# One ring of seven PSUM banks for dense products and scores, and a second oT buffer, in a two-layer graph kernel

## The chip, the cores and the metric

The kernel runs on one NeuronCore of a Trainium2 chip. A core has a matrix engine (TensorE, PE in the profile, with its weight loads as PEld), VectorE (DVE), ScalarE (ACT), GpSimd (POOL) and a sync engine (SP), which here issues every DMA. The engines run side by side; each takes its own instructions in the order in which they were written, and they meet at semaphores. The metric is the device time of one execution in microseconds; lower is better.

## What is computed

The input is x, 128 graphs of 128 nodes with 512 features, and an integer adjacency `adj` of 128 by 128 for each graph. There are two layers, each with a residual and a layer norm:

```python
# layer 0, on x
output = x @ weight;  q = x @ wq;  k = x @ wk
alpha = max(q @ k.T, 0) * (adj != 0)
x = layernorm(x + softmax(alpha, axis=1) @ output)
# layer 1, 16 heads of 32 features
q, k, v = heads(x @ Wq + bq), heads(x @ Wk + bk), heads(x @ Wv + bv)
scores = where(adj == 0, -inf, q @ k.T / sqrt(32))
x = layernorm(x + (softmax(scores) @ v) @ Wo + bo)
```

## The kernel before

The 128 graphs are done in 32 groups of four. The unit of work is a step `(what, k, age)`: step `what`, part `k`, of the group that entered `age` passes ago. The table `PASS` holds some 200 such steps in one order; `schedule` repeats it for every pass, and each engine walks the whole list and issues what belongs to it. So one pass works on three groups at a time: layer 0 of the newest (age 0), layer 1 of the one before (age 1), and the last output products of the one before that (age 2). Weights and activations are split into a high and a low f16 part, so each dense product of 128x512 outputs is 12 matmuls (4 blocks, 3 combinations of parts).

The steps that matter here, by the engine that runs them:

- PE: `t`, `alpha`, `z`, `g` are the dense products of layer 0; `q`, `k`, `v` the projections of layer 1 and `fin` the output projection. These eight are the "front" jobs (`FRONT_JOBS`). They write the banks `front0` to `front2` in rotation. `S` (part 0 to 3, one graph each) computes the scores of all 16 heads into the four banks `s_bank`; `PV` (16 parts, four heads of a graph each) multiplies probabilities by values into `pv_bank`. That makes the eight PSUM banks.
- After a front job of the kinds `t`, `z`, `q`, `k`, `v`, ACT writes the high part to SBUF (`front_hi`, its semaphore is `f_hi`), then DVE the low part (`front_lo`, the line of `lo_part`, L532), and its semaphore `f_free` gives the bank back. For `z` this pair makes the operand `bT` of `g`: PE's first `g` waits until the low part of `z` 3 is written.
- DVE's `sm` (16 parts, four 128x128 blocks each, L633) reads a score bank, adds the mask and finds the row maxima; ACT's `exp` reads the result. `sm` 4k to 4k+3 belong to `S` k, and `S` k+1 may write the score banks only when they are done.
- `P` (ACT high part, DVE low part, L532) scales the exponentials; SP's `pT` transposes them by DMA for `PV`. `o` (DVE, L648) normalizes `pv_bank`; `o_parts` (ACT high part L524, POOL low part L692) splits it; SP's `oT` (L314) transposes it by DMA into `oT`, and PE's `fin` reads that.
- After `g` (DVE L612 to L617 adds the residual and takes the statistics; POOL L680 to L685 makes scale and shift), `norm0` (ACT L486), `y_parts` (ACT L495 and POOL L689) and `yT` (SP L301, a DMA) lead to `k` 0, the first projection of the next layer, which waits for all four `yT`.

There is one `oT` buffer: `oT` k may be issued only when `fin` k-1 has read the last one. The queries and keys `qk` have two buffers, `oT`, `x_sb` one. Near the end of a pass PE's order is `z` 0, `z` 1, `S` 2, `PV` 3, `z` 2, `z` 3, `fin` 3, `g` 0, `g` 1, `g` 2, `PV` 4 to 7, `g` 3, `fin` 0, `PV` 8, `S` 3, `fin` 1, `k` 0.

Of the kernel before, what the change touches and what calls it, by code (L numbers as in the profile page):

```python
# [73 lines left out]
def graph_layers(nc, x, adj, w0, wq0, wk0, wq, bq, wk, bk, wv, bv, wo, bo, out):  # L95
    groups = x.shape[0] // GB
    steps = schedule(groups)
    job_at = {step: n for n, step in enumerate(s for s in steps if s[0] in FRONT_JOBS)}
    hi_at = {step: n for n, step in enumerate(s for s in steps if s[0] in HI_JOBS)}
# [4 lines left out]
    with ExitStack() as ctx:  # L104
# [58 lines left out]
        fbank = [ps(f"front{i}") for i in range(3)]  # L163
        s_bank = [ps(f"s_bank{i}") for i in range(4)]
# [16 lines left out]
        x_loaded = sem("x_loaded")  # L181
# [90 lines left out]
        def _(sp):  # L272
# [8 lines left out]
            def step(what, k, g):  # L281
                if what == "load":
                    if g:
                        sp.wait_ge(f_free, jobs_done(g - 1, "g", GB - 1))
                    for b in range(GB):
                        sp.dma_start(x_sb[:, b, :], x_d[g][b, :, :]).then_inc(x_loaded, 16)
# [38 lines left out]
        def _(pe):  # L325
# [29 lines left out]
            def step(what, k, g):  # L355
                def bank_for():

                    wait(pe, f_free, jobs_done(g, what, k) - len(fbank))
# [9 lines left out]
                elif what == "alpha":  # L368
                    if k == 0:
                        pe.wait_ge(f_free, jobs_done(g, "t", KT - 1))  # L370
# [15 lines left out]
                elif what == "g":  # L386
                    if k == 0:
                        pe.wait_ge(f_free, jobs_done(g, "z", KT - 1))
# [19 lines left out]
                elif what == "S":  # L408
                    if k == 0:
                        for projected in ("q", "k"):  # L410
                            pe.wait_ge(f_free, jobs_done(g, projected, KT - 1))
                    wait(pe, sm_ready, count(g, STEPS, 4 * k))
                    tok = slice(k * P, (k + 1) * P)
                    for t in range(KT):
                        for n, (a, b) in enumerate([(HI, HI), (HI, LO), (LO, HI)]):
                            for r in range(4):
                                rows = slice(r * DH, (r + 1) * DH)
                                mm = pe.matmul(s_bank[r][:, t * P:(t + 1) * P], qk[rows, g % 2, 0, a, t, tok],  # L418
                                               qk[rows, g % 2, 1, b, t, tok], start=(n == 0), stop=(n == 2))
# [19 lines left out]

        @block.scalar  # L440
        def _(act):
# [13 lines left out]
            def step(what, k, g):  # L455
# [9 lines left out]
                if what == "x_parts":  # L465
                    if k == 0:
                        act.wait_ge(x_loaded, count(g, 16 * GB, 16 * GB))
                        if g:
                            act.wait_ge(f_full, jobs_done(g - 1, "z", KT - 1))
                    act.activation(x_p[:, k, HI, :], x_sb[:, k, :], ACT.Copy, scale=X_SCALE).then_inc(xhi_ready, 1)  # L470
# [257 lines left out]
```

## Time and profile before

| | |
|---|---|
| time of three runs | 2683.68, 2680.67, 2672.53 us; median 2680.67 |
| the profiled execution's span, from first to last instruction | 2680.8 us |
| mean granted clock of TensorE in it, as a share of full speed | 0.976 |
| PE busy | 2508.5 us (94%) |
| DVE busy | 2000.7 us (75%) |
| ACT busy | 1984.6 us (74%) |
| POOL busy | 768.8 us (29%) |
| chain of work that ended last, by engine | PE 77%, DMA 8%, POOL 5%, ACT 4%, DVE 3% |

The span of the profiled execution is within 0.2 us of the median, so sums made against one hold for the other. PE's busy share is close to the whole span, but the end of a matmul is modelled, and the share is no measure of what a pass could be: what a pass loses is read from PE's waits and from the granted clock.

### The profile page before, as it was taken

The numbers are of one execution on the slowest core, as the hardware profiler recorded it, in microseconds if no ns is written. First come the engines' busy times: TensorE is split into PE (matmuls) and PEld (weight loads), VectorE is DVE, ScalarE is ACT, GpSimd is POOL, SyncE is SP. The second block draws the span as 40 slices with busy tenths as digits, with TensorE's granted clock in tenths as the row PEclk, the third lists the DMA queues.
The fourth block names the chain that finished last, engine by engine and source line by source line (L and its number), as shares of the span: only waits on it lengthen the run. The fifth ranks groups of instructions, "written<-read, shape, count | busy, mean of one in ns | idle before, by whom it ended". The sixth has DMA issues, their size and how long they took to land.

```text
span 2680.8 us, 69281 instructions
## 1 busy us (share of the span) xinstructions
PE 2508.5 (94%) x24648; PEld 1332.0 (50%) x24648; DVE 2000.7 (75%) x7124; ACT 1984.6 (74%) x6286; POOL 768.8 (29%) x1416
## 2 busy tenths in 40 slices
PE   6899999999999999999999999999999999999995
PEld 3445555445555545555445555445555445555452
DVE  4577877787777777777777777777777777777775
ACT  3477777777777777777777777777777777777776
POOL 0123331233332233331233322333331233322332
PEclk8999999999999999999999999999999999999997
DMA  4266656666556676656665656675656675656655
GB/s 151 69 122 131 125 106 127 122 138 131 120 107 128 124 137 127 121 105 126 121 136 119 128 107 125 129 135 125 127 107 128 122 138 120 126 103 125 131 96 111
DMA packets 1023114, 326.74 MB, mean 122 GB/s; under 512 B 969904, under 2 KB 986288, under 8 KB 1022768
## 3 DMA queue, kind: packets, MB, share of 16 engines
q1 hardware_dynamic: 1022768, 322.32, 60.5%
q8 instruction: 194, 3.18, 0.5%
q14 instruction: 152, 1.25, 0.2%
HBM read 49.55 MB, written 33.55 MB: 31 GB/s over the span
## 4 chain that ended last, share of the span: by engine, by line
PE 77%; DMA 8%; POOL 5%; ACT 4%; DVE 3%; issue 2%; SPq 1%; ACTq 0%; POOLq 0%; DVEq 0%
PE front L329 69%; PE pv_bank L329 4%; DMA pT<-p_p 4%; DMA oT<-o_p 3%; PE s_bank L418 3%; ACT e L511 2%; POOL y_p L689 2%; POOL ln L683 1%; ACT p_p L519 1%; POOL ln L680 1%; ACT y_sb L486 1%; DMA yT<-y_p 1%; POOL o_p L692 1%; DVE p_p L532 0%; POOL ln L685 0%
## 5 line engine op out<-in xcount | busy, mean ns | idle before, releaser
L511 ACT ACTIVATE e<-sm,nmax 128x128 f32<-128x128 f32 x2048 | 789.9, 388 | 52.8 <-DVE nmax L633 51.1
L633 DVE CUSTOM_DVE_ANT_0 sm<-s_bank,maskb 128x128 f32<-128x128 f32 x2048 | 458.6, 286 | 41.7 <-PE s_bank L418 41.5
L329 PE MATMUL front<-W_O,oT 128*128 128x512 f16 x1536 | 388.1, 407 | 73.0 <-DMA oT<-o_p 73.0
L692 POOL TENSOR_TENSOR o_p<-o_sb,o_p 128x512 f16<-128x512 f32 x128 | 152.2, 1189 | 1006.1 <-ACT o_p L524 1006.1
L532 DVE SCALAR_TENSOR_TENSOR p_p<-e,p_p 128x512 f16<-128x512 f32 x512 | 368.2, 719 | 84.5 <-ACT p_p L519 80.9
L511 ACT ACTIVATION_READ_ACCUMULATOR e<-sm,nmax 128x1 f32 x2048 | 386.1, 189 | 0.0
L329 PE MATMUL front<-yT,W_K 128*128 128x512 f16 x1536 | 352.7, 383 | 17.5 <-DMA yT<-y_p 17.4
L462 ACT ACTIVATE qk<-front,bqk 128x512 f16<-128x512 f32 x256 | 174.1, 685 | 247.5 <-PE front L329 247.1
L329 PE MATMUL front<-xT,W_A 128*128 128x512 f16 x1536 | 344.0, 381 | 9.7 <-DMA xT<-x_p 9.7
L329 PE MATMUL front<-W_V,yT 128*128 128x512 f16 x1536 | 352.3, 379 | 0.0
L329 PE MATMUL front<-yT,W_Q 128*128 128x512 f16 x1536 | 352.3, 379 | 0.0
L621 DVE SCALAR_TENSOR_TENSOR qk<-front,bqk,qk 128x512 f16<-128x512 f32 x256 | 190.3, 748 | 209.7 <-ACT qk L462 209.5
L329 PE MATMUL front<-W,bT 128*128 128x512 f16 x1536 | 341.7, 379 | 3.2 <-DVE bT L532 3.2
L519 ACT ACTIVATE p_p<-e 128x512 f16<-128x512 f32 x512 | 319.6, 624 | 7.2
L701 POOL TENSOR_TENSOR yb<-y_sb,bo_all 128x512 f32<-128x512 f32 x128 | 162.0, 1276 | 504.8 <-DVE z_sb L657 504.8
L329 PEld LDWEIGHTS front<-W_O,oT 128*128 128x128 f16 x1536 | 151.8, 103 | 262.3 <-DMA oT<-o_p 79.3
L532 DVE SCALAR_TENSOR_TENSOR bT<-front,bT 128x512 f16<-128x512 f32 x256 | 176.6, 690 | 103.6 <-ACT bT L460 97.4
L329 PEld LDWEIGHTS front<-yT,W_K 128*128 128x128 f16 x1536 | 148.2, 99 | 200.4 <-DMA yT<-y_p 24.7
L329 PEld LDWEIGHTS pv_bank<-v_p,pT 128*128 128x128 f16 x6144 | 195.7, 96 | 92.3 <-DMA pT<-p_p 36.9
L329 PEld LDWEIGHTS front<-xT,W_A 128*128 128x128 f16 x1536 | 145.7, 98 | 181.9 <-issue 13.0
L329 PEld LDWEIGHTS front<-W,bT 128*128 128x128 f16 x1536 | 147.8, 98 | 176.9 <-DVE bT L532 3.5
L329 PE MATMUL pv_bank<-v_p,pT 128*128 128x32 f16 x6144 | 209.9, 177 | 26.6 <-DMA pT<-p_p 22.8
(90 smaller groups left out, 3245.1 us busy)
## 6 DMA issues: line engine op xcount, KB each, us to landing
x_sb<-in_x SPq DMA_DIRECT2D x128, 256.0 KB, 3.7
out_x<-z_sb SPq DMA_DIRECT2D x128, 256.0 KB, 2.5
adj_i<-in_adj SPq DMA_DIRECT2D x32, 256.0 KB, 5.0
pT<-p_p SPq DMA_TRANSPOSE x512, 3.2
xT<-x_p SPq DMA_TRANSPOSE x128, 2.7
yT<-y_p SPq DMA_TRANSPOSE x128, 2.7
oT<-o_p SPq DMA_TRANSPOSE x128, 3.2
y_sb<-in_L_gnn_wq SPq DMA_DIRECT2D x1, 1024.0 KB, 5.8
```

What stands on the lines that cost most here:

```text
L329: mm = pe.matmul(bank, left(a), right(b), start=(k == 0 and n == 0), stop=(k == of - 1 and n == 2))
L418: mm = pe.matmul(s_bank[r][:, t * P:(t + 1) * P], qk[rows, g % 2, 0, a, t, tok], qk[rows, g % 2, 1, b, t, tok], start=(n == 0), stop=(n == 2))
L462: i = act.activation(dst, src, ACT.Identity, bias=bias, scale=scale)
L486: act.activation(y_sb[:, k, :], y_sb[:, k, :], ACT.Identity, bias=ln0[:, k, 10:11], scale=ln0[:, k, 9:10]).then_inc(y_ready, 1)
L511: act.activation(e1[:, k % 2, h, :], sm[:, count(g, STEPS, k) % SM_BUFS, h, :], ACT.Exp, scale=-1.0, bias=nmax[:, count(g, STEPS, k) % SM_ ...
L519: act.activation(p_p[:, count(g, STEPS, k) % P_BUFS, HI, :], e1[:, k % 2, :, :].rearrange("p h m -> p (h m)"), ACT.Copy, scale=P1_SCALE).t ...
L532: return dve.scalar_tensor_tensor(out=dst, in0=src, scalar=scale, in1=hi, op0=ALU.mult, op1=ALU.subtract)
L621: dve.scalar_tensor_tensor(out=qk[:, g % 2, n, LO, k, :], in0=front_bank(g, what, k)[:, :], scalar=bqk[:, n, k:k + 1], in1=qk[:, g % 2, n, ...
L633: last = dve.tensor_tensor_reduce(out=sm[:, count(g, STEPS, k) % SM_BUFS, h, :], in0=s_bank[quad][:, h * P:(h + 1) * P], in1=maskb[:, n, : ...
L689: pool.tensor_tensor(y_p[:, k, LO, :], y_sb[:, k, :], y_p[:, k, HI, :], ALU.subtract).then_inc(ylo_ready, 1)
L692: pool.tensor_tensor(o_p[:, LO, :], o_sb[:, :], o_p[:, HI, :], ALU.subtract).then_inc(olo_ready, 1)
L701: pool.tensor_tensor(yb[:, k, :], y_sb[:, k, :], bo_all[:, :], ALU.add).then_inc(yb_ready, 1)
```

## The change

- The three `front` banks and the four `s_bank` become one ring of seven. A front job takes the next bank, an `S` the next four. The bank of a turn is free when its holder of seven turns before has been read: `f_free` for a front job, `sm_ready` for a score block (`ring_free`).
- The single table is replaced by one table for each engine. PE's, ACT's and POOL's orders are those of before. SP's is as well, except that the four loads of x and the load of `adj` are now five steps that stand at the same place, each load of x with a wait of its own.
- DVE's order changes: the `sm` of a score product follow each other right after it. `sm` 6 and 7 move ahead of `P` 2 and `t` 1; `sm` 8 to 11 move from behind `P` 6, `o` 1 and `g` 3 to a place right after the low part of `z` 1; `sm` 15 moves ahead of `P` 11.
- `oT` gets two buffers: `oT` k waits for `fin` k-2 instead of k-1.
- `qk` has one buffer instead of two; ACT's first `q` or `k` of a group then waits for the last `S` of the group before, which stands ahead of it in PE's order.
- `x_loaded` becomes four semaphores, and some waits are written with the number that DVE's own order gives (`freed`).

```diff
+RING = 7
+OT_BUFS = 2
-PASS = [
...
+DVE_ORDER = [
...
+    ("v", 3, 1), ("z", 0, 0), ("z", 1, 0), ("sm", 8, 1), ("sm", 9, 1), ("sm", 10, 1), ("sm", 11, 1), ("o", 0, 1),
+    ("P", 5, 1), ("z", 2, 0), ("z", 3, 0), ("P", 6, 1), ("P", 7, 1), ("fin", 3, 2), ("g", 0, 0), ("g", 1, 0),
...
-        fbank = [ps(f"front{i}") for i in range(3)]
-        s_bank = [ps(f"s_bank{i}") for i in range(4)]
+        ring = [ps(f"ring{i}") for i in range(RING)]
...
+                def ring_free(turns):
+                    for turn in range(turn_of[what, k, g], turn_of[what, k, g] + turns):
+                        if turn >= RING:
+                            held, n, of = holders[turn - RING]
+                            if held == "sm":
+                                pe.wait_ge(sm_ready, count(of, STEPS, n + 1))
+                            else:
+                                pe.wait_ge(f_free, freed(of, held, n))
...
-                    if k:
-                        sp.wait_ge(f_full, jobs_done(g, "fin", k - 1))
+                    if k >= OT_BUFS:
+                        sp.wait_ge(f_full, jobs_done(g, "fin", k - OT_BUFS))
...
-                    wait(pe, sm_ready, count(g, STEPS, 4 * k))
+                    ring_free(QUADS)
```

DVE, from the low parts of `z` 0 and 1 (`bT<-front`, twice) to the work after `z` 3, in the kernel before. `p_p` is `P`, `o_sb` is `o`, `sm,nmax` is one block of an `sm`, `z_sb` is `fin`:

```order
L532 SCALAR_TENSOR_TENSOR bT<-front,bT 128x512 x2
L644 RECIPROCAL einv<-esum 128x16
L648 SCALAR_TENSOR_TENSOR o_sb<-pv_bank,einv 128x512
L532 SCALAR_TENSOR_TENSOR p_p<-e,p_p 128x512
L532 SCALAR_TENSOR_TENSOR bT<-front,bT 128x512 x2
L532 SCALAR_TENSOR_TENSOR p_p<-e,p_p 128x512
L633 ISA sm,nmax<-s_bank,maskb 128x128
```

The same place in the changed kernel; 16 blocks of `sm` stand where the "..." is entered and left:

```order
L575 SCALAR_TENSOR_TENSOR bT<-ring,bT 128x512 x2
L678 ISA sm,nmax<-ring,maskb 128x128
L678 ISA nmax 128x1
...
L689 RECIPROCAL einv<-esum 128x16
L693 SCALAR_TENSOR_TENSOR o_sb<-pv_bank,einv 128x512
L575 SCALAR_TENSOR_TENSOR p_p<-e,p_p 128x512
L575 SCALAR_TENSOR_TENSOR bT<-ring,bT 128x512 x2
L575 SCALAR_TENSOR_TENSOR p_p<-e,p_p 128x512 x2
L702 SCALAR_TENSOR_TENSOR z_sb<-ring,yb 128x512
```

Four whole `sm` (8 to 11) now stand between the low part of `z` 1 and `o` 0, `P` 5 and the low parts of `z` 2 and 3; `sm` 8 no longer stands between `P` 6 and `P` 7.

PE, `z` 3, `fin` 3 and the first two `g`, with the semaphores that each waits for, in the kernel before:

```order
L329 MATMUL front<-p,x_p 128x128 [waits f_free]
L329 MATMUL front<-p,x_p 128x128 x11
L329 MATMUL front<-W_O,oT 128x512 [waits f_free,oT_turned]
L329 MATMUL front<-W_O,oT 128x512 x11
L329 MATMUL front<-W,bT 128x512 [waits f_free]
```

The same place in the changed kernel:

```order
L364 MATMUL ring<-p,x_p 128x128 [waits f_free]
L364 MATMUL ring<-p,x_p 128x128 x11
L364 MATMUL ring<-W_O,oT 128x512 [waits f_free,oT_turned]
L364 MATMUL ring<-W_O,oT 128x512 x11
L364 MATMUL ring<-W,bT 128x512 [waits sm_ready,f_free]
```

The order is the same. The first `g` still waits for the low part of `z` 3 (`f_free`), and takes a bank that `sm` 8 has read (`sm_ready`).

## Rows read from the trace of the kernel before

**Rows 1.** PE's waits: engine, line, releaser, us in total, times, longest

```profile
PE front L329 <- DMA oT<-o_p: 73.0, 36, 3.3
PE s_bank L418 <- DVE nmax L633: 18.3, 32, 0.7
```

**Rows 2.** PE's timeline, two passes: start, us, what, [idle before it, releaser]

```profile
479.00 0.85 PE L418 MATMUL s_bank<-qk 32*128 32x128 f16 x48 [0.56 <-DVE nmax L633]
481.32 2.76 PE L329 MATMUL front<-W_O,oT 128*128 128x512 f16 x12 [1.48 <-DMA oT<-o_p]
484.42 2.76 PE L329 MATMUL front<-yT,W_K 128*128 128x512 f16 x12 [0.34 <-DMA yT<-y_p]
...
560.71 2.76 PE L329 MATMUL front<-W_O,oT 128*128 128x512 f16 x12 [1.46 <-DMA oT<-o_p]
```

**Rows 3.** PE's timeline: the product fin 1 of an early and of a late pass

```profile
163.29 2.76 PE L329 MATMUL front<-W_O,oT 128*128 128x512 f16 x12 [1.79 <-DMA oT<-o_p]
...
2499.27 5.07 PE L329 MATMUL front<-W_O,oT 128*128 128x512 f16 x12 [3.30 <-DMA oT<-o_p]
```

**Rows 4.** Busy time by stretch: PE, PEld, DVE, ACT, POOL, granted clock, DMA share, GB/s

```profile
1122.00:1130.00 8.00, 5.33 (x17) 2.07 (x18) 6.86 (x30) 7.91 (x31) 2.63 (x5) 0.79 1.09 213
```

**Rows 5.** PE's timeline, another pass, from S 2 to the products g

```profile
1345.10 0.85 PE L418 MATMUL s_bank<-qk 32*128 32x128 f16 x48
...
1350.12 7.93 PE L329 MATMUL front<-W,bT 128*128 128x512 f16 x36
```

**Rows 6.** DVE's timeline, same pass: z 1, o 0, z 2 with 3, g 0, g 1

```profile
1345.83 0.69 DVE L532 SCALAR_TENSOR_TENSOR bT<-front,bT 128x512 f16<-128x512 f32 x1 [0.28 <-ACT bT L460]
1346.44 0.24 DVE L644 RECIPROCAL einv<-esum 128x16 f32<-128x16 f32 x1
...
1347.92 1.46 DVE L532 SCALAR_TENSOR_TENSOR bT<-front,bT 128x512 f16<-128x512 f32 x2
...
1353.56 0.67 DVE L612 SCALAR_TENSOR_TENSOR y_sb<-front,x_sb 128x512 f32<-128x512 f32 x1
...
1355.50 0.69 DVE L612 SCALAR_TENSOR_TENSOR y_sb<-front,x_sb 128x512 f32<-128x512 f32 x1 [0.33 <-PE front L329]
```

**Rows 7.** DVE's timeline, first of sm 0 to 3 and what follows them

```profile
1317.50 0.28 DVE L633 CUSTOM_DVE_ANT_0 sm<-s_bank,maskb 128x128 f32<-128x128 f32 x1
...
1320.88 0.69 DVE L532 SCALAR_TENSOR_TENSOR p_p<-e,p_p 128x512 f16<-128x512 f32 x1
```

**Rows 8.** ACT's timeline, same pass as Rows 5: o_parts 0, z 3, exp 7

```profile
1347.55 0.62 ACT L524 ACTIVATE o_p<-o_sb 128x512 f16<-128x512 f32 x1
1348.07 0.59 ACT L460 ACTIVATE bT<-front 128x512 f16<-128x512 f32 x1
...
1349.07 0.40 ACT L511 ACTIVATE e<-sm,nmax 128x128 f32<-128x128 f32 x1
```

**Rows 9.** POOL's timeline, same pass: g 1's shift and the last y_parts

```profile
1357.22 0.54 POOL L680 TENSOR_SCALAR ln<-ln 128x1 f32<-128x1 f32 x1 [0.20 <-DVE ln L617]
...
1366.76 1.16 POOL L689 TENSOR_TENSOR y_p<-y_sb,y_p 128x512 f16<-128x512 f32 x1 [0.48 <-ACT y_p L495]
```

**Rows 10.** SP's timeline, same pass: yT 1, oT 1, yT 3

```profile
1362.63 2.06 SPq L301 DMA_TRANSPOSE yT<-y_p  x1
...
1364.79 1.25 SPq L314 DMA_TRANSPOSE oT<-o_p  x1
...
1367.94 1.23 SPq L301 DMA_TRANSPOSE yT<-y_p  x1
```

**Rows 11.** The page: DMA issues, the last number is us to landing

```profile
yT<-y_p SPq DMA_TRANSPOSE x128, 2.7
oT<-o_p SPq DMA_TRANSPOSE x128, 3.2
```

**Rows 12.** The kernel's end: POOL's o_parts 3, and the chain that ended last

```profile
2662.45 1.15 POOL L692 TENSOR_TENSOR o_p<-o_sb,o_p 128x512 f16<-128x512 f32 x1 [4.28 <-ACT o_p L524]
2665.86 3.06 DMA oT<-o_p
```

More of the change, by code:

```diff
@@ L54 @@
 SM_BUFS = 6
+X_BUFS = 1
+E_BUFS = 2
+OT_BUFS = 2
+RING = 7
 P_BUFS = 4
 PT_BUFS = 4
-PASS = [
[21 rows of a table removed]
+PE_ORDER = [
[7 rows of a table added]
+]
+ACT_ORDER = [
[7 rows of a table added]
+    ("y_parts", 1, 0), ("o_parts", 1, 1), ("norm0", 2, 0), ("y_parts", 2, 0), ("exp", 9, 1), ("norm0", 3, 0),
+    ("y_parts", 3, 0), ("P", 9, 1), ("exp", 10, 1), ("P", 10, 1), ("exp", 11, 1), ("P", 11, 1), ("exp", 12, 1),
+    ("P", 12, 1), ("norm1", 0, 1), ("exp", 13, 1), ("P", 13, 1), ("k", 0, 0), ("q", 0, 0), ("x_parts", 0, -1),
+    ("k", 1, 0), ("x_parts", 1, -1), ("q", 1, 0), ("exp", 14, 1),
+]
+DVE_ORDER = [
[9 rows of a table added]
+    ("q", 0, 0), ("x_parts", 0, -1), ("k", 1, 0), ("mask_size", 0, 0), ("x_parts", 1, -1), ("mask", 0, 0),
+    ("q", 1, 0),
+]
+POOL_ORDER = [
+    ("o_parts", 2, 2), ("residual1", 0, 1), ("residual1", 1, 1), ("o_parts", 3, 2), ("residual1", 2, 1),
+    ("fin", 2, 2), ("o_parts", 0, 1), ("residual1", 3, 1), ("fin", 3, 2), ("g", 0, 0), ("g", 1, 0), ("y_parts", 0, 0),
+    ("g", 2, 0), ("y_parts", 1, 0), ("o_parts", 1, 1), ("g", 3, 0), ("y_parts", 2, 0), ("y_parts", 3, 0),
+    ("fin", 0, 1), ("fin", 1, 1),
+]
+SP_ORDER = [
[3 rows of a table added]
+    ("load", 0, -1), ("load", 1, -1), ("load", 2, -1), ("load", 3, -1), ("adj", 0, -1), ("pT", 10, 1), ("pT", 11, 1),
+    ("xT", 0, -1), ("xT", 1, -1), ("pT", 12, 1), ("xT", 2, -1), ("pT", 13, 1), ("norm1", 0, 1), ("pT", 14, 1),
+    ("xT", 3, -1), ("pT", 15, 1),
 ]
@@ L83, with schedule, numbered @@
 HI_JOBS = ("t", "z", "q", "k", "v")
-def schedule(groups):
-    ages = [age for _, _, age in PASS]
-    return [(what, k, p - age) for p in range(min(ages), groups + max(ages)) for what, k, age in PASS if 0 <= p - age < groups]
+def schedule(order, groups):
+    ages = [age for _, _, age in order]
+    return [(what, k, p - age) for p in range(min(ages), groups + max(ages)) for what, k, age in order if 0 <= p - age < groups]
+def numbered(steps, jobs):
+    return {step: n for n, step in enumerate(s for s in steps if s[0] in jobs)}
 def count(g, per_group, k):
@@ L96, in graph_layers @@
     groups = x.shape[0] // GB
-    steps = schedule(groups)
-    job_at = {step: n for n, step in enumerate(s for s in steps if s[0] in FRONT_JOBS)}
-    hi_at = {step: n for n, step in enumerate(s for s in steps if s[0] in HI_JOBS)}
+    pe_steps, act_steps, dve_steps, pool_steps, sp_steps = (
+        schedule(order, groups) for order in (PE_ORDER, ACT_ORDER, DVE_ORDER, POOL_ORDER, SP_ORDER))
+    job_at = numbered(pe_steps, FRONT_JOBS)
+    hi_at = numbered(act_steps, HI_JOBS)
+    freed_at = numbered(dve_steps, FRONT_JOBS)
+    turn_of = {}
+    holders = []
+    for what, k, g in pe_steps:
+        if what in FRONT_JOBS:
+            turn_of[what, k, g] = len(holders)
+            holders.append((what, k, g))
+        elif what == "S":
+            turn_of[what, k, g] = len(holders)
+            holders += [("sm", QUADS * k + r, g) for r in range(QUADS)]
     x_d = x.rearrange("(g b) n d -> g b n d", b=GB)
@@ L180, in graph_layers @@
         setup_done = sem("setup_done")
-        x_loaded = sem("x_loaded")
+        x_loaded = [sem(f"x_loaded{b}") for b in range(GB)]
         adj_loaded = sem("adj_loaded")
@@ L247, in his_done, with freed, s_bank @@
             return hi_at[(*job, g)] + 1
+        def freed(g, *job):
+            return freed_at[(*job, g)] + 1
         def front_bank(g, *job):
-            return fbank[job_at[(*job, g)] % len(fbank)]
+            return ring[turn_of[(*job, g)] % RING]
+        def s_bank(g, n, r):
+            return ring[(turn_of["S", n, g] + r) % RING]
         def raw(words):
@@ L282, in step @@
                 if what == "load":
[L283 to L286, printed above, removed]
+                    if g >= X_BUFS:
+                        sp.wait_ge(f_free, freed(g - X_BUFS, "g", k))
+                    sp.dma_start(x_sb[:, g % X_BUFS, k, :], x_d[g][k, :, :]).then_inc(x_loaded[k], 16)
+                elif what == "adj":
                     wait(sp, adj01_ready, g)
@@ L417, in step @@
                                 rows = slice(r * DH, (r + 1) * DH)
-                                mm = pe.matmul(s_bank[r][:, t * P:(t + 1) * P], qk[rows, g % 2, 0, a, t, tok],
-                                               qk[rows, g % 2, 1, b, t, tok], start=(n == 0), stop=(n == 2))
+                                mm = pe.matmul(s_bank(g, k, r)[:, t * P:(t + 1) * P], qk[rows, 0, a, t, tok],
+                                               qk[rows, 1, b, t, tok], start=(n == 0), stop=(n == 2))
                     mm.then_inc(s_full, 1)
@@ L465, in step @@
                 if what == "x_parts":
[L466 to L470, printed above, removed]
+                    act.wait_ge(x_loaded[k], count(g, 16, 16))
+                    if k == 0 and g:
+                        act.wait_ge(f_full, jobs_done(g - 1, "z", KT - 1))
+                    act.activation(x_p[:, k, HI, :], x_sb[:, g % X_BUFS, k, :], ACT.Copy, scale=X_SCALE).then_inc(xhi_ready, 1)
                 elif what == "t":
```

78 lines of the change are left out of this document (41 added, 37 removed), and 45 rows, old and new, of tables (ACT_ORDER, DVE_ORDER, PASS, PE_ORDER).

## The prediction

> **What bounds the kernel now.** I read the chain that ended last first: three quarters of it is PE. So a pass is PE's work plus what PE waits for, and PE's list of waits comes next [rows 1]: 73.0 us go to `fin` products that wait for their `oT`, 18.3 us (32 times, at most 0.7) to `S` products that wait for `sm`. No front job waits for a bank in this list; the three banks before were enough. The change aims at just these two waits, and the question is what stands behind them.
>
> PE's timeline of one undisturbed pass shows all of it [rows 2]: 0.56 us before `S` 3, 1.48 before `fin` 1, 0.34 before `k` 0, the three within 6 us, and from one `fin` 1 to the next 560.71 - 481.32 = 79.39 us. The mean over 29 passes is (2499.27 - 163.29) / 29 = 80.55 us [rows 3]. The 1.15 us between them are passes in which a landing came late and the clock fell: 3.30 us of waiting before `fin` 1, after which its 12 matmuls took 5.07 us instead of 2.76 [rows 2, 3]. Around such a wait the granted clock is 0.79 over 8 us [rows 4], partly at the lower level of 1.2 GHz: 0.21 x 8 = 1.7 us lost.
>
> Why does `k` 0 wait although `fin` 1 was just late? Because it has a chain of its own. In the pass of rows 5, `g` 0 starts at 1350.12 and 36 matmuls take 7.93 us, so `g` 1 ends about 5.2 us later, at 1355.3. Its statistics reach POOL at 1357.22, and POOL is on this chain until the last `y_parts` starts at 1366.76, with one idle piece of 0.48 us, which ends on ACT's part of the same chain [rows 9]. `yT` 3 is issued at 1367.94 [rows 10] and lands 2.7 us later [rows 11]: 1370.65, 15.35 us after `g` 1's product. PE's own work in between is `g` 2, `g` 3, `fin` 0 and `fin` 1 (2.6 us each) and about 2.3 us of `PV` and `S`: 12.7 us. So PE must stand still for some 2.65 us between `g` 1 and `k` 0, wherever the pieces lie; the undisturbed pass has 0.56 + 1.48 + 0.34 = 2.4.
>
> **The change part by part.**
>
> *The sm of S 2 moved ahead.* This is the large term. DVE is free after the low part of `z` 1 at 1346.44 [rows 6], when `S` 2 (1345.10, 0.85 us) is done [rows 5], so `sm` 8 to 11 start at once. Four `sm` took 1320.88 - 1317.50 = 3.38 us [rows 7]. Everything behind them on DVE moves by that: `o` 0, `P` 5 and the low parts of `z` 2 and 3, which ended at 1347.92 + 1.46 = 1349.38 [rows 6]. `g` 0 started 0.74 us after that end [rows 5, 6] and needs it. ACT moves too: its `o_parts` 0 stands ahead of the high part of `z` 3 [rows 8] and now waits for the late `o` 0. By DVE's rows, `o` 0 ends near 1350.8, `o_parts` 0 and `z` 3's high part take 0.6 each, and the low part of `z` 3 ends near 1352.7. So PE's first `g`, ready at 1350.12, waits about 2.6 us (2.64 = 3.38 - 0.74 if all just shifts). I take 2.6.
>
> *What follows on ACT and DVE.* From `z` 3 on ACT is 3.3 us later (1348.07 to about 1351.35), `exp` 7 and `P` 7's high part with it [rows 8]. DVE reaches `g` 0 through `P` 7 and `fin` 3, so it comes 3.3 us later, near 1356.85, and `g` 1 another 1355.50 - 0.33 - 1353.56 = 1.6 us later [rows 6], at 1358.45. PE would have it ready at 1355.50 + 2.6 = 1358.1. That is another 0.35 us: the chain from `g` 1 to `k` 0 starts 2.95 us late. `pT` 5 to 7 are late as well, but `PV` 4 to 7 stand behind three `g` products, which move by 2.6 us; I cost them at nothing. If that cover failed, the 0.7 us of difference would be paid: 22 us in all.
>
> *The waits that go.* `S` 3 finds its banks read: 0.56 us less. `oT` 1 no longer waits for `fin` 0. In the pass of rows 10 that gives 0.1 us, since `yT` 1 held SP until 1362.63 + 2.06 = 1364.69 and `oT` 1 went out at 1364.79; had `yT` 1 taken 1.23 us as `yT` 3 did, 0.9. Both are worth nothing to the pass as long as `k` 0 waits for `yT` 3: they are added to that wait. They do give slack, since an `oT` landing up to about 1 us late is no longer felt.
>
> *Half clock after the new wait.* Unknown: no wait of 2.6 us in one piece at this place is in the trace. Bounds: nothing, as in rows 2, where 2.0 us of idle in two pieces was followed by full speed; and 1.7 us in every pass, as after the 3 us waits [rows 3, 4]. It lies between them; I take half, 0.85 us.
>
> *What is lost now to late landings and half clock* (1.15 us a pass): all of it may stay, or what lies beyond the new slack (about 0.4). I take 0.8, nearer to the upper end, since a wait of 3.3 us [rows 3] exceeds the slack.
>
> *The rest.* `sm` 6, 7 and 15 move by one or two steps in stretches without any wait of PE; the loads of x issue as before, only with their own waits; the ring's waits are fulfilled when PE comes to them; the single `qk` waits for an `S` that stands ahead of it on PE. Zero each. At the end of the kernel `o_parts` 3 is done at 2662.45 + 1.15 = 2663.6, and `oT` 3 goes out only at 2665.86, with `fin` 2 [rows 12]: with two buffers 2.2 us are saved, once.
>
> *Sum.* A pass: 79.39 + 2.95 + 0.85 + 0.8 = 83.99 us, against 80.55: 3.44 more. 31 passes have both a `z` and the `sm` of the group before: 106.6 us. Less 2.2: +104.4, so 2680.8 + 104.4 = 2785 us. The profiled span stands 0.1 us over the median of the runs, so this is the time as well. Ends: 79.39 + 2.95 + 0 + 0.4 gives +2.19 a pass, 2747 us; 79.39 + 2.95 + 1.7 + 1.15 gives +4.64, 2822 us.
>
> **The rivals.**
>
> *Faster: the two waits go and the new one does not come.* If the low part of `z` 3 still ended within 0.74 us of its old place, the pass would be at best the undisturbed one in every pass (`k` 0 waits for `yT` 3 anyway): -1.15 x 31 - 2 = 2643 us. For it speaks that rows 1 names these waits as the largest; against it that DVE's instructions stand behind each other in the row, 3.38 us of `sm` in front. It decides at 0.74 us. 7 in 100.
> A further result would be that `k` 0 follows without any wait, the three waits of rows 2 all gone with late landings: (80.55 - 77.0) x 31 = 110 us less, 2571 us. That is how the Trainium skill would read it (Perfetto Trace Analysis, Optimization Strategy): the same gap, repeating on the engine that should be full, can mean too few buffers. The wait before `fin` 1 does repeat in each pass; but SP's row of `yT` 1 and the `yT` 3 landing speak for a chain, not for a missing buffer. I give it 1 in 100, within the 7.
>
> *Nearly paid back.* If the chain from `g` 1 to `yT` 3 gave way by the 2.4 us that PE waits there now, because DVE is rid of `sm` 9 to 11 in this stretch, a pass would be 83.99 - 2.4 = 81.6 us: +1.05 x 31 = 2711 us. For it: DVE has 2.5 us less to do there. Against it: POOL, not DVE, is busy through the chain [rows 9], and its instructions are the same. 12 in 100, the times from 2695 to 2745 with it.
>
> *Worse:* half clock in each pass, the late landings undiminished, and `PV` waits on top: over 2822 us, 6 in 100.
>
> **How the numbers follow.** The forecast's own range of 2747 to 2822 gets 70 in 100, the rivals 7, 12 and 6, and 5 in 100 are left for a time within 0.5%, about what a measurement of this kernel can tell from no change. So faster 0.07, same 0.05, slower 0.88. The range goes down to 2715, into the case that is nearly paid back, and up to 2825.
>
> **What would show it.** In the changed kernel's profile: a new wait of PE of about 2.6 us before the first `W,bT` matmul in each of 31 passes, ended by DVE's `bT`; no wait of `S` for `nmax`; waits before `fin` 1 that are about as long as before, or move to `k` 0 (ended by `yT`); 15.4 to 15.8 us from `g` 1's end to `k` 0; a `fin` 1 to `fin` 1 period of 82 us in undisturbed passes. The forecast is wrong if `z` 3's low part ends before `fin` 3 does, if `k` 0 comes 13 us after `g` 1, or if half clock after the new wait is so regular that the passes reach 85 us.

## The result, and the profile after

The changed kernel takes 2794.7 us (median of 4 runs, 2791.8 to 2797.6) against 2680.5 us of the kernel before: a ratio of 1.0419, with a 95% interval of 1.0398 to 1.044. It is 114 us slower. The profiled execution spans 2794.5 us, with a granted clock of 0.969 (0.976 before).

PE's waits in the changed kernel (engine, line, releaser: us in total, times, longest), which answer to [rows 1]:

```profile
PE ring L364 <- DMA oT<-o_p: 81.3, 35, 4.3
PE ring L364 <- DVE bT L575: 80.9, 33, 5.0
PE pv_bank L364 <- DMA pT<-p_p: 33.4, 32, 3.7
PE ring L364 <- DMA yT<-y_p: 23.1, 15, 8.7
```

The wait of `S` for `nmax` is gone. The one for `oT` is not shorter: 81.3 us against 73.0. A new wait of 80.9 us is ended by DVE's `bT`. One of the page's groups of instructions (busy time, mean ns of one, idle time before them with what ended most of it) says which products have it:

```profile
L364 PE MATMUL ring<-W,bT 128*128 128x512 f16 x1536 | 375.0, 405 | 79.5 <-DVE bT L575 79.5
```

It is the `g` products, `W,bT`; their mean of 405 ns is above the 379 ns of the `q` products' matmuls, which wait for nothing in this list, so some of them ran slower.

Now one place, PE's timeline of the changed kernel, in two passes and then at four `fin` 1 (start, us, what, idle before it and what ended that):

```profile
395.24 0.85 PE L462 MATMUL ring<-qk 32*128 32x128 f16 x48
...
402.86 7.94 PE L364 MATMUL ring<-W,bT 128*128 128x512 f16 x36 [2.44 <-DVE bT L575]
...
485.41 9.63 PE L364 MATMUL ring<-W,bT 128*128 128x512 f16 x36 [2.43 <-DVE bT L575]
...
169.96 2.76 PE L364 MATMUL ring<-W_O,oT 128*128 128x512 f16 x12 [2.21 <-DMA oT<-o_p]
...
2609.27 4.45 PE L364 MATMUL ring<-W_O,oT 128*128 128x512 f16 x12 [2.98 <-DMA oT<-o_p]
...
2272.81 2.76 PE L364 MATMUL ring<-W_O,oT 128*128 128x512 f16 x12 [2.29 <-DMA oT<-o_p]
...
2354.95 2.76 PE L364 MATMUL ring<-W_O,oT 128*128 128x512 f16 x12 [2.29 <-DMA oT<-o_p]
```

`S` 2 ends at 396.09 and `g` 0 starts 6.77 us later, after 2.44 us of idle; before, 1350.12 - 1345.95 = 4.17 us, without a gap [rows 5]. The gap is 2.43 to 2.44 us in 30 passes and 5.0 in the first. The mean pass, by the two `fin` 1 that are 29 passes apart, is (2609.27 - 169.96) / 29 = 84.11 us, against 80.55 [rows 3]. The rows at 485.41 show the second cost: 9.63 us for the 36 matmuls instead of 7.94. It took 9.57 to 9.63 us in 18 of the 30 passes with the wait of 2.44 us, and 10.64 in the first pass.

Granted clock (the number after the five busy times) around the two:

```profile
484.00:492.00 8.00, 6.59 (x23) 2.70 (x24) 5.69 (x11) 5.48 (x21) 3.86 (x8) 0.79 0.68 131
402.00:410.00 8.00, 7.14 (x34) 3.25 (x35) 6.37 (x13) 4.93 (x20) 4.00 (x9) 1.00 0.72 132
```

DVE's timeline of the first of these passes has the reason, and in the last line the same read of `g` 1 in the other pass:

```profile
396.58 0.28 DVE L678 CUSTOM_DVE_ANT_0 sm<-ring,maskb 128x128 f32<-128x128 f32 x1
...
400.24 0.69 DVE L693 SCALAR_TENSOR_TENSOR o_sb<-pv_bank,einv 128x512 f32<-128x512 f32 x1
400.85 0.68 DVE L575 SCALAR_TENSOR_TENSOR p_p<-e,p_p 128x512 f16<-128x512 f32 x1
401.45 1.36 DVE L575 SCALAR_TENSOR_TENSOR bT<-ring,bT 128x512 f16<-128x512 f32 x2
...
408.52 0.67 DVE L657 SCALAR_TENSOR_TENSOR y_sb<-ring,x_sb 128x512 f32<-128x512 f32 x1
...
492.48 0.69 DVE L657 SCALAR_TENSOR_TENSOR y_sb<-ring,x_sb 128x512 f32<-128x512 f32 x1 [0.95 <-PE ring L364]
```

The four `sm` run from 396.58 to about 400.0, and `o` 0, `P` 5 and the low parts of `z` 2 and 3 stand behind them. The low part of `z` 3 ends at 402.81, and `g` 0 starts 0.05 us later. ACT's row shows the other half of it, the idle time that `o_parts` 0 ends ahead of `z` 3's high part:

```profile
400.97 0.63 ACT L567 ACTIVATE o_p<-o_sb 128x512 f16<-128x512 f32 x1 [3.17 <-DVE o_sb L693]
401.50 0.58 ACT L504 ACTIVATE bT<-ring 128x512 f16<-128x512 f32 x1
```

DVE reads `g` 1 at 408.52 - 396.09 = 12.43 us after `S` 2, and at 13.85 in the passes of the second kind; before it was 1355.50 - 1345.95 = 9.55 [rows 5, 6].

`k` 0 does not pay just that, for POOL stands in between. Its `residual1` 3 (the line of `yb`) waits for DVE's `fin` 3; behind it come scale and shift of `fin` 3, `g` 0 and `g` 1, then the first `y_parts`. POOL's timeline in the kernel before, in the pass of rows 5:

```profile
1352.84 1.28 POOL L701 TENSOR_TENSOR yb<-y_sb,bo_all 128x512 f32<-128x512 f32 x1 [3.42 <-DVE z_sb L657]
...
1358.88 1.16 POOL L689 TENSOR_TENSOR y_p<-y_sb,y_p 128x512 f16<-128x512 f32 x1
```

The same in the two passes of the changed kernel:

```profile
406.27 1.27 POOL L746 TENSOR_TENSOR yb<-y_sb,bo_all 128x512 f32<-128x512 f32 x1 [3.44 <-DVE z_sb L702]
...
410.85 0.19 POOL L725 TENSOR_SCALAR ln<-ln 128x1 f32<-128x1 f32 x1
...
412.36 1.16 POOL L734 TENSOR_TENSOR y_p<-y_sb,y_p 128x512 f16<-128x512 f32 x1
...
494.21 0.54 POOL L725 TENSOR_SCALAR ln<-ln 128x1 f32<-128x1 f32 x1 [1.23 <-DVE ln L662]
...
495.88 1.16 POOL L734 TENSOR_TENSOR y_p<-y_sb,y_p 128x512 f16<-128x512 f32 x1
```

In the first of them POOL has no wait from `residual1` 3 to `y_parts` 0. It takes up `g` 1 at 410.85, 0.7 us after DVE has the statistics (410.14). Its row starts with DVE's `fin` 3, 406.27 - 396.09 = 10.18 us after `S` 2 (before, 6.89), and the first `y_parts` comes at 412.36 - 396.09 = 16.27 (before, 12.93): 3.3 us later, not 2.88. In the second pass DVE's `g` 1 is what comes last; POOL waits 1.23 us for it, and the first `y_parts` comes 17.24 us after `S` 2, 4.3 us later. From there `k` 0 takes 11.8 us in the least disturbed passes of both kinds, as before.

### The profile page after: what moved, and what is told of

Its sections match the earlier page's. It is cut to its first block, busy times and chain, and to the rows that moved or that the text cites. A ratio compares the mean times of both kernels' runs of the same rounds, so it can differ in the third digit from the quotient of the medians.

```text
span 2794.5 us, 69568 instructions
## 1 busy us (share of the span) xinstructions
PE 2537.7 (91%) x24648; PEld 1336.6 (48%) x24648; DVE 2011.8 (72%) x7124; ACT 1989.6 (71%) x6286; POOL 768.3 (27%) x1416
## 3 DMA queue, kind: packets, MB, share of 16 engines
q8 instruction: 195, 3.19, 0.5%
## 4 chain that ended last, share of the span: by engine, by line
PE 62%; DVE 9%; POOL 8%; DMA 8%; ACT 7%; issue 4%; SPq 2%; ACTq 0%; DVEq 0%; POOLq 0%
PE ring L364 56%; DMA pT<-p_p 5%; DVE sm L678 3%; PE pv_bank L364 3%; ACT e L554 3%; POOL y_p L734 3%; DMA oT<-o_p 2%; POOL ln L728 2%; PE ring L462 2%; ACT p_p L562 1%; DVE bT L575 1%; ACT y_sb L529 1%; POOL ln L725 1%; DVE p_p L575 1%; SPq L336 1%
## 5 line engine op out<-in xcount | busy, mean ns | idle before, releaser
L678 DVE CUSTOM_DVE_ANT_0 sm<-ring,maskb 128x128 f32<-128x128 f32 x2048 | 448.7, 286 | 77.8 <-PE ring L462 77.8
L364 PE MATMUL ring<-W_O,oT 128*128 128x512 f16 x1536 | 379.7, 400 | 81.3 <-DMA oT<-o_p 81.3
L364 PE MATMUL ring<-W,bT 128*128 128x512 f16 x1536 | 375.0, 405 | 79.5 <-DVE bT L575 79.5
L364 PE MATMUL ring<-yT,W_K 128*128 128x512 f16 x1536 | 350.6, 382 | 23.1 <-DMA yT<-y_p 23.1
L666 DVE SCALAR_TENSOR_TENSOR qk<-ring,bqk,qk 128x512 f16<-128x512 f32 x256 | 189.9, 748 | 230.0 <-ACT qk L506 229.8
L364 PE MATMUL ring<-xT,W_A 128*128 128x512 f16 x1536 | 344.8, 381 | 9.7 <-DMA xT<-x_p 9.7
L364 PE MATMUL ring<-W_V,yT 128*128 128x512 f16 x1536 | 352.3, 379 | 0.0
L364 PE MATMUL ring<-yT,W_Q 128*128 128x512 f16 x1536 | 352.1, 379 | 0.0
L506 ACT ACTIVATE qk<-ring,bqk 128x512 f16<-128x512 f32 x256 | 173.4, 685 | 242.7 <-PE ring L364 242.7
L364 PEld LDWEIGHTS ring<-W,bT 128*128 128x128 f16 x1536 | 153.4, 103 | 285.8 <-DVE bT L575 94.6
L364 PE MATMUL pv_bank<-v_p,pT 128*128 128x32 f16 x6144 | 210.0, 177 | 39.4 <-DMA pT<-p_p 33.4
```

The costliest lines, as they stand in the source:

```text
L364: mm = pe.matmul(bank, left(a), right(b), start=(k == 0 and n == 0), stop=(k == of - 1 and n == 2))
L506: i = act.activation(dst, src, ACT.Identity, bias=bias, scale=scale)
L666: dve.scalar_tensor_tensor(out=qk[:, n, LO, k, :], in0=front_bank(g, what, k)[:, :], scalar=bqk[:, n, k:k + 1], in1=qk[:, n, HI, k, :], op ...
L678: last = dve.tensor_tensor_reduce(out=sm[:, count(g, STEPS, k) % SM_BUFS, h, :], in0=s_bank(g, n, quad)[:, h * P:(h + 1) * P], in1=maskb[: ...
```

## The experiments

### Which part of the change costs

*Only DVE's order of the changed kernel*, in the kernel before, with its banks and one `oT`; the table is the changed kernel's:

```diff
+DVE_ORDER = [
...
+]
-            run_steps(step)
+            run_steps(step, dve_steps)
```

> The kernel before with its three front banks, four score banks, one oT buffer and two qk, and only DVE's order taken from the changed kernel. Theory A: the same wait of about 2.4 us before the first g and 2785 to 2805 us. Theory B (the ring): no more than 2700 us.

*The changed kernel with one `oT`:*

```diff
-OT_BUFS = 2
+OT_BUFS = 1
```

> The changed kernel with one oT buffer again. Theory A: oT 1 goes out some 0.6 us later in the passes where fin 0 ends last, most of it hidden by the wait of k 0 for yT 3: 2794 to 2804 us. If the second oT buffer or what it lets SP issue earlier were what costs, the time would fall by 20 us or more.

*The kernel before with two `oT`*, and for their space one `qk`; three banks, four score banks and the old order stay:

```diff
-        oT = sb("oT", [P, 2, KT, P], F16)
+        oT = sb("oT", [P, 2, 2, KT, P], F16)
-                    if k:
-                        sp.wait_ge(f_full, jobs_done(g, "fin", k - 1))
+                    if k >= 2:
+                        sp.wait_ge(f_full, jobs_done(g, "fin", k - 2))
```

> The kernel before with two parts of the change alone: two oT buffers, and the single qk that makes room for them. Theory A (k 0 waits for yT 3 whatever fin 1 does): 0 to 0.6 us less in a pass, 2660 to 2682 us. Theory C (the repeated wait before fin 1 means a missing buffer): 1.5 us or more in each pass, below 2635 us.

Measured: the order alone 2807.9 us (ratio 1.0462, 1.0447 to 1.0478), one `oT` 2810.0 (1.0464, 1.0443 to 1.0485), two `oT` alone 2664.1 (0.9927, 0.9912 to 0.9941). The first two are 3 and 6 us above what was expected, the third is in the range of theory A. PE's waits with the order alone:

```profile
PE front L345 <- DMA oT<-o_p: 93.6, 36, 3.9
PE front L345 <- DVE bT L548: 80.9, 33, 5.0
```

With the old banks the wait for `bT` is 80.9 us to the tenth. So the loss is DVE's order: +125 us against the 2682.9 us that the kernel before took beside these runs. The ring, the single `qk` and the rest add 2810.0 - 2807.9 = 2 us, which single runs of 2800.0 to 2812.3 us can't tell from nothing. The second `oT` takes some 12 to 15 us back (12 by the ratios, 2810.0 - 2794.7 = 15); in the kernel before, two `oT` with one `qk` take 16 to 19 (2664.1 against 2680.5 or 2682.9). The ring with the old order of DVE wasn't tried: PE's `g` 1 takes the bank of `sm` 9 there, and `sm` 9 stood behind `g` 2 on DVE, so neither could go on. The ring asks for an earlier `sm`, though not for four of them in front of `z` 2.

PE's waits with two `oT` alone, which answer to [rows 1], and one pass of it, near that of [rows 2]:

```profile
PE front L329 <- DMA oT<-o_p: 43.2, 35, 2.8
PE pv_bank L329 <- DMA pT<-p_p: 38.1, 36, 5.2
PE front L329 <- DMA yT<-y_p: 35.0, 26, 8.7
```

```profile
484.32 2.76 PE L329 MATMUL front<-W_O,oT 128*128 128x512 f16 x12 [0.94 <-DMA oT<-o_p]
487.93 2.76 PE L329 MATMUL front<-yT,W_K 128*128 128x512 f16 x12 [0.85 <-DMA yT<-y_p]
```

What `fin` 1 no longer waits (0.94 for 1.48), `k` 0 does (0.85 for 0.34): in an undisturbed pass `k` 0 starts 11.43 to 11.46 us after `PV` 7's end, as before (11.48). The gain is in the clock. Its mean rises from 0.976 to 0.988, and the `fin` matmuls together are busy 360.7 us instead of 388.1: `fin` 1 ran at half clock in 3 of 31 passes instead of 17. PE's idle time did not fall: between the two `fin` 1 that are 29 passes apart, as above, it is 3.38 us a pass, before 3.30, while PE's instructions take 76.50 us instead of 77.25. That the wait before `fin` 1 is now cut in smaller pieces goes with it; that this is why the clock fell less often was not tested.

### Why the order costs: the wait before g 0, or DVE's read of g 1

*The changed kernel with `sm` 8 to 11 right behind the low part of `z` 3:*

```diff
-    ("z", 0, 0), ("z", 1, 0), ("sm", 8, 1), ("sm", 9, 1), ("sm", 10, 1), ("sm", 11, 1), ("o", 0, 1), ("P", 5, 1), ("z", 2, 0), ("z", 3, 0),
+    ("z", 0, 0), ("z", 1, 0), ("o", 0, 1), ("P", 5, 1), ("z", 2, 0), ("z", 3, 0), ("sm", 8, 1), ("sm", 9, 1), ("sm", 10, 1), ("sm", 11, 1),
```

> The changed kernel with one edit in DVE's order: sm 8 to 11 stand right behind the low part of z 3 instead of ahead of o 0. Theory A (the place of the four sm in DVE's row is the cause): the wait before the first g falls from 2.44 us to at most 0.2; DVE still does 3.4 us of sm ahead of g 0 and g 1 and reaches g 1 some 1.5 us later than in the kernel before, so the time falls to 2715 to 2735 us and not to 2681. Theory B (the shared ring costs, since products wait for banks that scores hold): the waits move to other banks and the time stays within 1% of 2795 us.

*The same with `sm` 8 and 9 ahead of `o` 0 and only 10 and 11 behind `z` 3:*

```diff
-    ("sm", 8, 1), ("sm", 9, 1), ("sm", 10, 1), ("sm", 11, 1), ("o", 0, 1), ("P", 5, 1), ("z", 2, 0), ("z", 3, 0),
+    ("sm", 8, 1), ("sm", 9, 1), ("o", 0, 1), ("P", 5, 1), ("z", 2, 0), ("z", 3, 0), ("sm", 10, 1), ("sm", 11, 1),
```

> The changed kernel with sm 10 and 11 put behind the low part of z 3, and sm 8 and 9 left ahead of o 0. Theory A (what counts is how late DVE has z 3 and then g 1): two sm are 1.69 us, so the wait before the first g falls from 2.44 to about 0.75 us; DVE has as much to do ahead of g 1 as with all four behind z 3, so the time is near that kernel's 2729 us: 2712 to 2740. Rival (each sm ahead of z 2 costs its own share): half way between 2729 and 2795, 2762 us.

Measured: 2729.1 us (1.0173, 1.0156 to 1.019) and 2729.0 (1.0184, 1.0169 to 1.0199), both as theory A has it. The gap before `g` 0 is 0.09 us in the first and 0.75 in the second, yet the times are equal. So the gap isn't what is paid. What the two share is that all four `sm` still stand ahead of `fin` 3, `g` 0 and `g` 1 on DVE. DVE reads `g` 1 11.0 and 10.9 us after `S` 2, 1.4 us later than before, and `fin` 3 at 7.9 and 7.8, where it was 6.1. It is `fin` 3 that sets `k` 0 here: POOL has no wait from there to its first `y_parts`, which comes at 14.85 and 14.75 us, 1.9 and 1.8 later than before, and in the least disturbed passes so does `k` 0 (26.66 and 26.60 us after `S` 2, before 24.77). Timelines of the first (`S` 2 ended at 385.02): DVE's read of `g` 1, which PE had done near 394.8, then POOL's `g` 1, without idle time before it, and its first `y_parts`:

```profile
396.02 0.67 DVE L646 SCALAR_TENSOR_TENSOR y_sb<-ring,x_sb 128x512 f32<-128x512 f32 x1
...
398.36 0.19 POOL L714 TENSOR_SCALAR ln<-ln 128x1 f32<-128x1 f32 x1
...
399.86 1.16 POOL L723 TENSOR_TENSOR y_p<-y_sb,y_p 128x512 f16<-128x512 f32 x1
```

The wait has only moved. In PE's list of the first, `bT` is down to 4.6 us and `fin` 1 pays:

```profile
PE ring L353 <- DMA oT<-o_p: 115.4, 35, 4.7
```

### What bounds g 1 to k 0

*The kernel before with the low part of `o_parts` 1 on DVE, behind `g` 3*, which takes 1.15 us out of POOL's row:

```diff
-    ("pT", 11, 1), ("g", 3, 0), ("y_parts", 2, 0),
+    ("pT", 11, 1), ("g", 3, 0), ("o_lo", 1, 1), ("y_parts", 2, 0),
```

> The kernel before with the low part of o_parts 1 computed by DVE, right behind g 3, instead of by POOL: 1.15 us of work leaves POOL's row between g 1 and yT 3. Theory D (POOL's row bounds the way from g 1 to k 0): yT 3 lands about 1.1 us earlier and the time falls to 2640 to 2660 us. Theory E (g 3's own way through DVE, POOL, ACT, POOL and the DMA bounds it): yT 3 lands 0.3 us earlier at most, and oT 1 a little later: 2668 to 2695 us.

Measured: 2677.5 us (0.9992, 0.9981 to 1.0004), no difference, as theory E has it. PE's and POOL's timelines of one pass:

```profile
483.96 0.85 PE L418 MATMUL s_bank<-qk 32*128 32x128 f16 x48 [1.11 <-DVE nmax L633]
485.72 2.76 PE L329 MATMUL front<-W_O,oT 128*128 128x512 f16 x12 [0.92 <-DMA oT<-o_p]
488.99 2.76 PE L329 MATMUL front<-yT,W_K 128*128 128x512 f16 x12 [0.50 <-DMA yT<-y_p]
```

```profile
481.73 0.54 POOL L683 TENSOR_SCALAR ln<-ln 128x1 f32<-128x1 f32 x1 [1.00 <-DVE ln L617]
...
485.03 1.16 POOL L692 TENSOR_TENSOR y_p<-y_sb,y_p 128x512 f16<-128x512 f32 x1 [0.48 <-ACT y_p L495]
```

POOL now stands idle 1.00 us and waits for `g` 3's statistics; the last `y_parts` comes no earlier, and `yT` 3 lands 11.57 us after `PV` 7, against 11.43. So there is a second chain beside POOL's row: from `g` 3 through DVE, POOL, ACT, POOL and the transpose to `k` 0. In the kernel before both end within some 0.2 us of each other, and a shorter POOL row alone brings nothing.

*Fill the gap instead:* the kernel with two `oT`, with `v` 3 moved behind `g` 3 on all engines (it needs nothing of `g`), `S` 2 ahead of `z` 0, and each `yT` waiting only for the `v` that read its place:

```diff
-    ("fin", 2, 2), ("v", 3, 1), ("PV", 1, 1), ("z", 0, 0), ("PV", 2, 1), ("z", 1, 0), ("S", 2, 1), ("o", 0, 1),
+    ("fin", 2, 2), ("PV", 1, 1), ("S", 2, 1), ("z", 0, 0), ("PV", 2, 1), ("z", 1, 0), ("o", 0, 1),
-    ("exp", 9, 1), ("sm", 10, 1), ("sm", 11, 1), ("sm", 12, 1),
+    ("exp", 9, 1), ("v", 3, 1), ("sm", 10, 1), ("sm", 11, 1), ("sm", 12, 1),
```

> The kernel before with two oT buffers and one qk, and two products moved on all engines: v 3 from ahead of z 0 to behind g 3, so that PE has 2.6 us of independent work between g 3 and k 0, and S 2 from behind z 1 to ahead of z 0; each yT waits only for the v that read the same part. Theory A (PE stands still between g 3 and k 0 because yT 3 has a way of fixed length, and any independent product fits in): 1.5 to 2 us less in a pass than the 2664 us of the kernel with two oT buffers: 2600 to 2625 us. Rival (the moved v 3 delays ACT and DVE on that way, or z 0 waits for p0 as long as is gained): 2655 us or more.

Measured: 2669.0 us (0.9965, 0.9944 to 0.9986), so the rival. The wait for `oT` nearly went, and others came in its place:

```profile
PE front L331 <- DVE bT L534: 33.5, 33, 1.5
PE s_bank L420 <- DVE nmax L635: 29.2, 33, 2.5
PE front L331 <- DVE p L534: 25.2, 32, 4.5
PE front L331 <- DMA yT<-y_p: 22.7, 15, 8.7
...
PE front L331 <- DMA oT<-o_p: 3.3, 5, 1.9
```

*Two more moves against these:* `v` 3 behind `sm` 11 alone, and with it `z` 2 and 3 right behind `z` 1:

```diff
-    ("exp", 9, 1), ("v", 3, 1), ("sm", 10, 1), ("sm", 11, 1), ("sm", 12, 1),
+    ("exp", 9, 1), ("sm", 10, 1), ("sm", 11, 1), ("v", 3, 1), ("sm", 12, 1),
```

> The run of 2668.97 us with v 3 moved behind sm 11 alone; z 2 and z 3 stay. Theory A: the 0.88 us a pass before S 3 goes, the 0.97 before g 0 stays: 2669 - 27 = 2642, so 2630 to 2652 us. Rival (waits only move to k 0 and PV): 2660 to 2675 us.

```diff
-    ("z", 1, 0), ("o", 0, 1),
+    ("z", 1, 0), ("z", 2, 0), ("z", 3, 0), ("o", 0, 1),
...
-    ("P", 5, 1), ("z", 2, 0),
+    ("P", 5, 1),
...
-    ("yT", 1, 0), ("z", 3, 0), ("oT", 1, 1),
+    ("yT", 1, 0), ("oT", 1, 1),
```

> Before with two oT and one qk, v 3 in the gap behind g 3, S 2 ahead of z 0 as in the run of 2668.97 us, and now two more moves: z 2 and z 3 stand right behind z 1 in every engine's order (ahead of o 0, P 5 and PV 3), and v 3 stands behind sm 11. Theory A (the wait of 0.97 us a pass before g 0 and that of 0.88 before S 3, which ate what v 3 filled, come from DVE's order alone): both are gone or under 0.3 us each, 2669 - 31 x 1.85 = 2612, so 2600 to 2632 us. Rival (the pass is bounded by the chain from g 3 through yT 3 to k 0 and by DVE's whole work; waits only move): waits of the same sum stand before k 0 or PV, and the time is 2655 us or more.

Measured: 2668.1 us (0.9943, 0.9926 to 0.996) for the first, the rival again, and 2651.8 (0.9894, 0.9867 to 0.992) for both, 20 us above the range of theory A and 3 below the rival's bound. PE's waits of the second:

```profile
PE front L331 <- DMA yT<-y_p: 39.1, 28, 8.7
PE front L331 <- DMA oT<-o_p: 28.6, 34, 2.7
```

The waits for `bT` and `nmax` went from all but the first passes, and about three quarters of them came back before `fin` 1 and `k` 0. The cause was looked for in DVE's row once more: with `fin` 3 and `P` 7 ahead of it DVE read `g` 1 at 6.6 us behind the start of `g` 0, against 5.4 in the kernel before. So a last run moves *`fin` 3 ahead of `exp` 7, `sm` 8 and `P` 7*; on PE nothing moves:

```diff
-    ("exp", 7, 1), ("sm", 8, 1), ("P", 7, 1), ("fin", 3, 2), ("g", 0, 0),
+    ("fin", 3, 2), ("exp", 7, 1), ("sm", 8, 1), ("P", 7, 1), ("g", 0, 0),
```

> The run of 2652 us (two oT, one qk, S 2 ahead of z 0, z 0 to z 3 in a row, v 3 behind g 3 and behind sm 11) with one move: fin 3 stands ahead of exp 7, sm 8 and P 7, so on DVE it comes 2.2 us earlier and no longer between P 7 and g 0. PE's order is the same. There DVE reads g 1 at 6.6 us behind g 0's start on PE, against 5.4 in the kernel before, and k 0 came 0.75 us later against g 0 than in the kernel before (22.53 against 21.78, medians). Theory A (the time at which DVE reads g 1 sets k 0): DVE's g 1 comes 1.0 to 1.3 us earlier, k 0 as well, 2652 - 31 x 1.1 = 2618, so 2608 to 2630 us. Rival (g 3's own way to k 0, some 8.8 us from DVE's g 3, sets it then): k 0 gains at most 0.3 to 0.5 us, 2636 to 2645 us. Second rival (P 7 later, so pT 7 and PV 7 late): 2650 us or more.

Measured: 2639.1 us (0.9843, 0.9818 to 0.9868). That is faster than both kernels, by 1.6% against the one before. By size it is the first rival's range, but the rows show neither mechanism. DVE's read of `g` 1 came only 0.17 us earlier, since `P` 7 waits for ACT, but `k` 0 came 0.61 us earlier; and `g` 3's own way has some 1 us to spare (`k` 0 comes 9.8 us after DVE's `g` 3, where 8.8 was enough in the kernel before). POOL's row tells why, first in the run of 2652, then in this one:

```profile
467.29 1.28 POOL L703 TENSOR_TENSOR yb<-y_sb,bo_all 128x512 f32<-128x512 f32 x1 [2.96 <-DVE z_sb L659]
468.65 0.19 POOL L682 TENSOR_SCALAR ln<-ln 128x1 f32<-128x1 f32 x1
...
473.38 1.16 POOL L691 TENSOR_TENSOR y_p<-y_sb,y_p 128x512 f16<-128x512 f32 x1
```

```profile
469.72 0.54 POOL L682 TENSOR_SCALAR ln<-ln 128x1 f32<-128x1 f32 x1 [0.17 <-DVE ln L619]
...
471.38 1.16 POOL L691 TENSOR_TENSOR y_p<-y_sb,y_p 128x512 f16<-128x512 f32 x1
```

In the first, POOL's work that `fin` 3 releases stands right ahead of `g` 0's and `g` 1's; the first `y_parts` starts at 473.38, 10.42 us after `g` 0 (462.96). In the second it starts 9.80 us after (461.58): 0.62 us earlier, and that is what `k` 0 gained. `fin` 3 is read earlier on DVE, and POOL is through with it when `g` 1 comes: in the second it waits 0.17 us for `g` 1. Here POOL's row was the later of the two chains, so a shorter one paid.

## Why the prediction was right, and where it was not

The forecast was 2785 us, slower by 104; measured are 114. By its steps:

- *The new wait before `g` 0*, 2.6 us: 2.44 (5.0 in the first pass), in every pass, ended by DVE's `bT`. The steps behind it (`sm` first, then `o` 0, `o_parts` 0, `z` 3's high part, its low part) stand in the rows in that order.
- *DVE's read of `g` 1*, 2.95 us later: 12.43 - 9.55 = 2.88 at full clock. The runs with the `sm` behind `z` 3 show that the gap itself doesn't carry the cost: a gap of 0.09 or of 0.75 us gave the same time. The prediction had added the start of the chain to `k` 0, not the gap, and that was the right sum; where that chain starts it had wrong (below).
- *Half clock after the new wait*, 0.85: in 17 of the 29 passes between the two `fin` 1 the first `y_parts` is 17.24 - 16.27 = 0.97 us later than in the others, which is 0.57 us a pass. The middle of two bounds was taken for want of a row, so it is luck that it came near.
- *Late landings and half clock elsewhere*, 0.8: 84.11 - 79.39 - 3.33 - 0.57 = 0.82 us are left (3.33 is what the first `y_parts` is late at full clock), where it was 80.55 - 79.39 = 1.16. In the two runs with the new order and one `oT` the same sum leaves 0.99 and 1.18, so the slack that the prediction gave to the second `oT` is there. `PV`'s longer waits for `pT` (33.4 us in PE's list, before 22.8) are within this rest; the prediction had put only `PV` 4 to 7 into its sum, at nothing, and the wait that grew is `PV` 10's.
- *The period of an undisturbed pass*, 82 us: from `fin` 1 at 2272.81 to that at 2354.95, both passes at full clock, 82.14.
- *The sum:* 84.11 us a pass, against 83.99. Of the 114 us, 103.3 lie in these 29 passes (3.56 each), 6.7 ahead of them, with the first pass's wait of 5.0 us (before, 1.75) among it, and 3.7 behind. The 2.2 us for the end of the kernel are there too, in the chain that ended last, where the last `oT` now goes out as soon as POOL's part is done [rows 12].

```profile
2780.96 1.17 POOL o_p L737
...
2782.14 3.05 DMA oT<-o_p
```

Two steps failed.

- *"The chain from `g` 1 to `k` 0 starts 2.95 us late"* is mis-sized, since it lets POOL be free when `g` 1 comes. `fin` 3, which is late on DVE by the same 3.3 us, keeps POOL until after `g` 1 is ready. At full clock the first `y_parts` and `k` 0 are 3.33 us late, and only in the passes with half clock is it DVE's `g` 1 that counts. This term is 0.38 too small, that for half clock 0.28 too large; the sum is nearer than its terms because the two offset each other.
- *POOL alone from `g` 1 to `k` 0* gave about the right length by half of the mechanism: 15.25 us in the undisturbed passes of the kernel before, for 15.35. In the changed kernel the least is 15.27 where `g` 0 ran at half clock and 16.0 where it didn't, and the median 16.4 (16.4 before as well), so the 15.4 to 15.8 that were to show it hold for few passes. There are two chains of about the same length, POOL's row and `g` 3's own way, and the later one sets `k` 0. With POOL's row alone, the run that lightens it by 1.15 us would have gained; it gained nothing. It did no harm to the forecast, because the change pushes both back.

*That the waits which go are worth nothing* held for the undisturbed pass. In the mean the second `oT` is worth some 0.4 to 0.6 us a pass (12 to 19 us in 31), as less half clock and fewer late waits, and the prediction had 0.35 of it in the 0.8 above.

The rule of the Trainium skill (Perfetto Trace Analysis, Optimization Strategy) that a gap repeating on the engine that should be full can mean too few buffers was weighed at 1 in 100 for 2571 us. The run with the second `oT` in the kernel before bears on it: the time fell by 0.7%, but PE's waits went elsewhere (for `oT` from 73.0 to 43.2 us, for `yT` from 17.4 to 35.0, for `pT` from 22.8 to 38.1). For this gap the measurement decides against the rule.

## What to carry to other kernels

Work that is moved up on an engine's queue is paid for by whatever stands behind it, so look for the first instruction behind it that another engine's long chain starts from, here DVE's `fin` 3, which releases POOL's row, and then `g` 1, and price the move there and not at the gap that PE shows. Where a wait of a fixed length ends a pass, removing one of its causes only moves it; with independent work put into it the last run took 0.9% less (2664 to 2639 us), but only once each queue that the filler passes was put in order too. What those other moves would give without the filler was not tried. Before giving a chain to one engine, look for a second chain that ends at the same place, and test by shortening one alone.

## What the runs showed of the hardware

The same wait of 2.44 us, at the same place behind the same work, was followed by half clock in 18 passes and by full clock in 12: the rows of the pass itself (2.44 and 7.94, 2.43 and 9.63) don't tell the two apart. Where `g` 0 kept full clock, `fin` 1 of that pass ran at half clock in 8 of the 12; where it didn't, in 7 of the 18. What decides between them stays open.

Late landings of `oT` 1 (4.6 to 4.9 us where 3.05 is usual; 9 of 32 in the kernel before) each overlap in the records with a 16 KB packet of the queue for instructions. Three others overlap one too and landed within 3.1 us. The queue's total in the changed kernel's page is:

```profile
q8 instruction: 195, 3.19, 0.5%
```

195 packets with 3.19 MB are 16 KB each. That they delay the transposes was not tested, and such a packet alone is not enough for it.
